# Routed expert biases: a broadcast row added on VectorE in place of a one-hot product on TensorE

## The diff under test

The one-hot rows, their product and the split biases are gone. For each slot, SyncE reads the expert's number from the table and issues a transfer that broadcasts its row of 512 biases from HBM to 128 partitions (`bb`, two buffers). VectorE adds it to the whole bank as it empties it into `ub`; ScalarE takes the gelu of the gate half in place; VectorE, which waits for that at once, multiplies the halves in place. Waits on `rup_pe` become waits on `cut_pe` or `ub_dve`, and the counts of waits on set-up work are shortened.

```diff
             b2_s = sb2("b2_s", [80, 512], F32R)
-            rb_s = sb2("rb_s", [128, 512], F32R)
+            bb = sb2("bb", [128, 2, 512])
             xg_at = here()
             xg = sb2("xg", [128, 2, 512], F32R)
             xgl = over("xgl", [128, 2, 512], low + 8192, F32R)
             xs = sb2("xs", [128, 4, 512])
-            rgl = sb2("rgl", [128, 2, 256])
-            rhb = sb2("rhb", [128, 2, 256])
...
+            def fetch_bias(j):
+                if j < NS:
+                    if j >= 2:
+                        w.wait_ge(ub_dve, j - 1)
+                    if j:
+                        w.wait_ge(d_bb, 16 * j)
+                    ex = e.value_load(tab[0:1, 0, j:j + 1], min_val=0, max_val=E - 1)
+                    e.dma_start(bb[:, j % 2, :], rb[bass.ds(ex, 1), :].to_broadcast([128, 512])).then_inc(d_bb, 16)
...
                 elif kind == "take":
                     if n == 0:
                         load(GB)
+                        for j in range(2):
+                            fetch_bias(j)
                         for j in range(2, NSLOT):
                             fetch_w(j)
+                elif kind == "rup":
+                    fetch_bias(n + 2)
...
-            w.wait_ge(d_b, 48)
-            w.wait_ge(pad_dve, 5)
+            w.wait_ge(d_b, 32)
             e.activation(b2_s[:, :], wst[0:80, 1536:2048], ACT.Copy).then_inc(b_act, 1)
-            e.activation(rb_s[0:48, :], wst[0:48, 2048:2560], ACT.Copy).then_inc(b_act, 1)
...
                 elif kind == "rup":
                     q = n % 2
-                    w.wait_ge(rup_pe, n + 1)
-                    w.wait_ge(h_dve, N1)
-                    if n >= 2:
-                        w.wait_ge(rh_dve, n - 1)
-                    e.activation(rgl[:, q, :], bank[PM.bank[step]][:, 0:256], ACT.Gelu).then_inc(rgl_act, 1)
+                    w.wait_ge(ub_dve, n + 1)
+                    e.activation(ub[:, q, 0:256], ub[:, q, 0:256], ACT.Gelu).then_inc(rgl_act, 1)
...
-            w.wait_ge(b_act, 2)
-            e.tensor_tensor(rb_s[32:48, :], wst[32:48, 2048:2560], rb_s[32:48, :], ALU.subtract).then_inc(b_dve, 1)
...
-                    e.tensor_scalar(ohs[0:16, :], ej[0:16, :], pidx[0:16, 0:1], None, ALU.is_equal).then_inc(route_dve, 1)
-                    e.tensor_scalar(ohs[32:48, :], ej[32:48, :], pidx[32:48, 0:1], None, ALU.is_equal).then_inc(route_dve, 1)
...
                 elif kind == "take":
                     q = n % 2
-                    w.wait_ge(route_dve, 5)
                     if n >= 2:
-                        w.wait_ge(rup_pe, n - 1)
-                    e.tensor_copy(ohj[0:16, q, :], ohs[0:16, n:n + 1].to_broadcast([16, 128])).then_inc(ohj_dve, 1)
-                    e.tensor_copy(ohj[32:48, q, :], ohs[32:48, n:n + 1].to_broadcast([16, 128])).then_inc(ohj_dve, 1)
+                        w.wait_ge(cut_pe, 4 * (n - 1))
...
                 elif kind == "rup":
                     q = n % 2
-                    w.wait_ge(rgl_act, n + 1)
+                    w.wait_ge(cut_pe, 4 * (n + 1))
+                    w.wait_ge(d_bb, 16 * (n + 1))
                     if n >= 2:
                         w.wait_ge(rturn_pe, n - 1)
                     else:
                         w.wait_ge(hT_hi, N1)
                         w.wait_ge(hT_lo, N1)
-                    e.tensor_tensor(rhb[:, q, :], bank[PM.bank[step]][:, 256:512], rgl[:, q, :], ALU.mult).then_inc(rh_dve, 1)
+                    e.tensor_tensor(ub[:, q, :], bank[PM.bank[step]][:, :], bb[:, q, :], ALU.add).then_inc(ub_dve, 1)
+                    w.wait_ge(rgl_act, n + 1)
+                    e.tensor_tensor(ub[:, q, 256:512], ub[:, q, 256:512], ub[:, q, 0:256], ALU.mult).then_inc(rh_dve, 1)
...
                         products(ps[:, :], 1, lambda a_, _: (xg, xgl)[a_][:, q, 128 * k:128 * k + 128],
-                                 lambda b_, _: cut[c % NCUT][:, b_, :], first=k == 0, last=False).then_inc(cut_pe, 1)
-                    w.wait_ge(ohj_dve, 2 * n + 2)
-                    w.wait_ge(b_dve, 2)
-                    e.matmul(ps[:, :], ohj[:, q, :], rb_s[:, :], start=False, stop=True).then_inc(rup_pe, 1)
+                                 lambda b_, _: cut[c % NCUT][:, b_, :], first=k == 0, last=k == 3).then_inc(cut_pe, 1)
...
-                        m = e.transpose(ps[:, k * 128:(k + 1) * 128], rhb[:, q, k * 128:(k + 1) * 128], ident[:, :])
+                        m = e.transpose(ps[:, k * 128:(k + 1) * 128], ub[:, q, 256 + k * 128:384 + k * 128], ident[:, :])
...
-    rb = np.zeros((48, 512), np.float32)
-    rb[0:16] = rb[32:48] = cat([a[S + "rgb"], a[S + "rb1"]], axis=1)
+    rb = cat([a[S + "rgb"], a[S + "rb1"]], axis=1)
```

More of the change, by code:

```diff
@@ L818, in program @@
             xs = sb2("xs", [128, 4, 512])
-            rgl = sb2("rgl", [128, 2, 256])
-            rhb = sb2("rhb", [128, 2, 256])
+            ub = sb2("ub", [128, 2, 512])
             hr = sb2("hr", [128, 2, 256])
@@ L836, in program @@
             vb = sb2("vb", [1, 168])
-            ohs = sb2("ohs", [48, 80])
-            ohj = sb2("ohj", [128, 2, 128], F32R)
-            pidx = sb2("pidx", [48, 1])
             wd = sb2("wd", [128, 2, NT, 2], I32)
@@ L883, in program @@
         d_wr, d_xr2, d_ys = sems("d_wr", NSLOT), sems("d_xr2", 4), sems("d_ys", 4)
-        take_pe, xg_act, xg_dve, ohj_dve = sem("take_pe"), sem("xg_act"), sem("xg_dve"), sem("ohj_dve")
+        take_pe, xg_act, xg_dve, d_bb = sem("take_pe"), sem("xg_act"), sem("xg_dve"), sem("d_bb")
         cut_act, cut_dve, cut_pe = sem("cut_act"), sem("cut_dve"), sem("cut_pe")
-        rup_pe, rgl_act, rh_dve = sem("rup_pe"), sem("rgl_act"), sem("rh_dve")
+        ub_dve, rgl_act, rh_dve = sem("ub_dve"), sem("rgl_act"), sem("rh_dve")
         rturn_pe, hr_act, rdown_pe, yo_act = sem("rturn_pe"), sem("hr_act"), sem("rdown_pe"), sem("yo_act")
@@ L908, in bank_free @@
                 w.wait_ge(sem_, PA.nth[(reader, *(was[1:3] if was[0] == "wo" else was[1:]))])
-        moe_read_by = {"up": h_dve, "cT": cT_act, "down": zs_dve, "take": xg_dve, "rup": rh_dve,
+        moe_read_by = {"up": h_dve, "cT": cT_act, "down": zs_dve, "take": xg_dve, "rup": ub_dve,
                        "rturn": hr_act, "rdown": yo_act}
@@ L1153, in _ @@
                     e.dma_start(wst[0:80, 1536:2048], b2k).then_inc(d_b, 16)
-                    e.dma_start(wst[0:48, 2048:2560], rb).then_inc(d_b, 16)
                 elif kind == "xtload":
@@ L1194, in fetch_w @@
                 if j < NS:
-                    w.wait_ge(route_dve, 10)
+                    w.wait_ge(route_dve, 8)
                     if j >= NSLOT:
@@ L1728, in _ @@
                             oh[:, 1, :, :].rearrange("p t e -> p (t e)"), ALU.add).then_inc(m_dve, 1)
-            e.memset(rb_s[:, :].bitcast(F32), 0.0).then_inc(pad_dve, 1)
             e.tensor_tensor(comb[:, :, :], oh[:, 0, :, :], pwb(0), ALU.mult).then_inc(dve_own, chain.up())
@@ L1748, in _ @@
                 e.memset(comb3[:, :, c:c + SH].bitcast(F32), 1.0).then_inc(comb_lo, 1)
-            w.wait_ge(b_act, 3)
+            w.wait_ge(b_act, 2)
             e.tensor_tensor(comb3[:, :, 64:64 + E], comb[:, :, :], comb3[:, :, 0:E], ALU.subtract).then_inc(comb_lo, 1)
-            e.memset(ohs[:, :], 0.0).then_inc(dve_own, chain.up())
-            e.memset(ohj[:, :, :].bitcast(F32), 0.0).then_inc(dve_own, chain.up())
             te, ta, tc, be = sm[:, 0:16], sm[:, 16:32], sm[:, 32:48], sm[:, 48:64]
@@ L1780, in route @@
                     c3 = cmp_[:, 0:512].rearrange("p (e j) -> p e j", e=E)
-                    w.wait_ge(io_pool, 6)
+                    w.wait_ge(io_pool, 4)
                     e.tensor_tensor(c3, ne.rearrange("p (e o) -> p e o", o=1).to_broadcast([128, E, 32]),
@@ L1809, in route @@
                     tend = ta
-                    w.wait_ge(io_pool, 8)
+                    w.wait_ge(io_pool, 6)
                     c3 = v3(cmp_[:, 0:1280])
@@ L1843, in route @@
                             *((dve_own, chain.up()) if k + 1 < (NSLOT + E - 2) // NSLOT + 1 else (route_dve, 1)))
-                    w.wait_ge(route_dve, 6)
+                    w.wait_ge(route_dve, 4)
                     e.tensor_copy(tab[0:1, 0, :], ej[0:1, :]).then_inc(route_dve, 1)
@@ L2009, in _ @@
             w.wait_ge(io_pool, 4)
-            e.iota(pidx[0:16, :], pattern=[[0, 1]], base=0, channel_multiplier=1,
+            e.iota(vb[0:1, 1:81], pattern=[[16, 20], [0, 4]], base=0, channel_multiplier=0,
                    allow_small_or_imprecise_dtypes=True).then_inc(io_pool, 1)
             w.wait_ge(io_pool, 5)
[L2013 to L2018, removed]
             e.iota(io[:, 0:1280], pattern=[[1, 80], [0, E]], base=0, channel_multiplier=0,
@@ L2262, in _ @@
                 elif kind == "cT":
-                    w.wait_ge(b_act, 4)
+                    w.wait_ge(b_act, 3)
                     w.wait_ge(comb_lo, 3)
```

## What the kernel has to compute

```python
B, S, D, F, E, SH, K = (2, 512, 512, 256, 16, 2, 2)   # the batch is 8 here
def _experts_all(x, g, gb, w1, b1, w2, b2):
    y = jax.nn.gelu(jnp.einsum('bsd,edf->bsef', x, g) + gb, approximate=False)
    y = y * (jnp.einsum('bsd,edf->bsef', x, w1) + b1)
    return jnp.einsum('bsef,efd->bsed', y, w2) + b2
aff = jax.nn.sigmoid(jnp.einsum('bsd,de->bse', x, wa))
topk_p, topk_i = jax.lax.top_k(aff, K)
topk_p = topk_p / jnp.sum(topk_p, axis=-1, keepdims=True)
combine = jnp.sum(jax.nn.one_hot(topk_i, E, dtype=x.dtype) * topk_p[..., None], axis=2)
routed = jnp.einsum('bsed,bse->bsd', _experts_all(x, rg, rgb, rw1, rb1, rw2, rb2), combine)
shared = jnp.sum(_experts_all(x, sg, sgb, sw1, sb1, sw2, sb2), axis=2)
return x + shared + routed
```

## Baseline

| | |
|---|---|
| median of 3 runs | 1645.6 us (1642.42 to 1649.91) |
| the profiled execution | 1642.65 us, span 1640.9 us |
| TensorE busy, whole span | 1460.4 us (89%) |
| VectorE, ScalarE, GpSimd busy | 1025.5, 979.5, 575.3 us |
| 1400 to 1500 us of the span (routed slots) | TensorE 98.17, VectorE 69.86, ScalarE 71.37, GpSimd 52.28 us busy, granted clock 1.00 |
| DMA share in 1400 to 1500 us | 0.59, 123 GB/s |

### Its profile

One profiled execution on the slowest core, in us unless ns is written; L12 is line 12 of the kernel. 1 busy time (PEld: TensorE's weight loads), 2 busy tenths in 40 slices (PEclk: granted clock), 3 DMA queues, 4 the chain that ended last, 5 costly groups with the idle time before them and its releaser, 6 DMA issues. The chain is left out here.

```text
span 1640.9 us, 24609 instructions
## 1 busy us (share of the span) xinstructions
PE 1460.4 (89%) x7003; PEld 1008.1 (61%) x7003; DVE 1025.5 (62%) x2075; ACT 979.5 (60%) x2423; POOL 575.3 (35%) x828
## 2 busy tenths in 40 slices
PE   4698899889989888998779889989999999999985
PEld 4464665556655565664348668766676666666874
DVE  4565568576776766766544562276667667675267
ACT  3676677676777866777652311166667767775243
POOL 2022232322323223232122147435555555553024
PEclk9676997989989898898779999999999999999998
DMA  5453464554655455464352639756777666664766
GB/s 164 63 91 53 92 142 95 94 136 91 155 98 121 100 108 139 81 133 96 133 186 102 238 51 191 124 138 139 226 182 179 136 167 134 136 131 63 269 224 237
DMA packets 115966, 223.15 MB, mean 136 GB/s; under 512 B 26421, under 2 KB 52614, under 8 KB 111944
## 3 DMA queue, kind: packets, MB, share of 16 engines
q1 hardware_dynamic: 96088, 180.08, 43.2%
q0 software_dynamic: 19744, 41.50, 13.4%
HBM read 219.28 MB, written 72.50 MB: 178 GB/s over the span
## 5 line engine op out<-in xcount | busy, mean ns | idle before, releaser
L1582 DVE TENSOR_REDUCE mr<-bank 128x1 f32<-128x512 f32 (+3 forms) x352 | 214.9, 632 | 113.9 <-PE bank L2158 112.2
L1334 ACT ACTIVATE bank<-bank,mr 128x384 f32<-128x384 f32 (+3 forms) x512 | 255.6, 503 | 34.8 <-DVE mr L1582 34.6
L1351 ACT ACTIVATE P<-bank 128x512 f32<-128x512 f32 x320 | 183.1, 597 | 112.8 <-PE bank L2172 111.1
L1916 DVE TENSOR_TENSOR cut<-ring,cut 128x512 fp32r<-128x512 f32 x316 | 197.2, 687 | 55.8 <-ACT cut L1463 52.2
L2087 PE MATMUL bank<-cut,xg 128*128 128x512 f32 x632 | 205.0, 406 | 14.4 <-DVE cut L1916 14.4
L2156 PE MATMUL bank<-Ks,Qs 96*128 96x384 f32 (+3 forms) x512 | 173.5, 409 | 42.9 <-ACT P L1351 18.5
L1463 ACT ACTIVATE cut<-ring 128x512 fp32r x316 | 173.6, 623 | 53.5 <-DMA ring<-in_w 48.5
L1980 POOL TENSOR_SCALAR_AFFINE_SELECT P<-P 128x256 f32<-128x256 f32 (+1 forms) x192 | 93.2, 487 | 283.7 <-ACT P L1351 281.2
L2087 PE MATMUL bank<-xt,ws 128*128 128x512 f32 x768 | 182.7, 396 | 0.8 <-DVE hb L1714 0.8
L2172 PE MATMUL bank<-Qs,Ks 98*128 98x512 f32 x320 | 154.8, 521 | 24.0 <-ACT bank L1334 11.5
L2070 POOL DMA_INDIRECT z_scratch<-wst,pl x79 | 125.9, 1594 | 135.2 <-ACT wst L1484 118.5
(11 more groups left out here) (235 smaller groups left out, 2559.4 us busy)
## 6 DMA issues: line engine op xcount, KB each, us to landing
ring<-in_w SPq DMA_DIRECT2D x79, 1024.0 KB
ring<-in_w SPq DMA_DIRECT2D x79, 512.0 KB
Qs<-st SPq DMA_DIRECT2D x192, 128.0 KB, 4.9
xt<-xt_scratch SPq DMA_DIRECT2D x32, 512.0 KB, 6.9
xt_scratch<-xt SPq DMA_DIRECT2D x30, 512.0 KB, 5.5
xin<-in_x SPq DMA_DIRECT2D x8, 1024.0 KB, 6.6
rd<-rt_scratch SPq DMA_DIRECT2D x64, 128.0 KB, 2.6
xf<-x_scratch SPq DMA_DIRECT2D x8, 1024.0 KB, 9.8
```

The lines of the kernel that those rows point to most:

```text
L1334: m = e.activation(ps[:, o * k:o * k + k], ps[:, o * k:o * k + k], ACT.Exp, scale=-1.0, bias=mr[:, G % 2, c:c + 1], accum_out=se[:, G % 2, ...
L1351: e.activation(Pt[:, p, :], bank[PA.bank[step]][:, :], ACT.Exp, scale=-1.0).then_inc(s_exp, 1)
L1582: e.tensor_reduce(mr[:, G % 2, 0:16].rearrange("p (h i) -> p h i", i=4)[:, h:h + n, i:i + 1], bank[PA.bank["max", b, p, j]][:, 0:n * k].re ...
L1916: e.tensor_tensor(cut[n % NCUT][:, 1:2, :], ring[:, bass.ds(place, 1), 512 * k:512 * k + 512], cut[n % NCUT][:, 0:1, :], ALU.subtract).the ...
```

## A guess before measuring

TensorE was taken to set the pace in the routed stage. 18 us saved, less 3.5 and 4 us, left 10.5 us, plus about 1 us for dropped setup: 1634 us predicted, range 1624 to 1645 us.

## Timing with the edit

Change in run time: +4.1%.

The kernel became slower: 1715.74 us (median of 10 runs, 1711.33 to 1724.47) against 1647.37 us for the kernel before (10 runs), a ratio of 1.0409 with a 95% interval of 1.0381 to 1.0437. That is about 68 us. The profiled execution has a span of 1703.8 us against 1640.9 us.

A forecast was written before the change was run, and what follows sets the result against it.

The forecast's parts named there:

- What the product costs: Routed stage: removing the one-hot product saves 0.23 us in each of 79 slots, 18 us, all on the path.
- The longer chain on VectorE and ScalarE does not reach TensorE: Routed slots: neither the added time (bank add 0.69 us) nor VectorE's wait for the gelu should reach TensorE.
- What the expert changes give back: Expert changes: 10 late weight loads lose 3.5 us to shorter slots and 4 us to broadcasts queued ahead of them.
- SyncE's in-order waits: Rival: SyncE's waits for broadcasts delay most weight loads by 3 us, giving back 30 us: 1658 us; slower, chance 0.08.

## Review

### Why the prediction was wrong

The main cause is the 79 broadcasts of a bias row, one per slot, in SyncE's order ahead of the weight loads and in the same queue; a second cause, the gelu behind the add, took away the slack that had hidden late weights. Four kernels show the size of each. With both causes the kernel took 1715.7 us; without the broadcasts 1672.2 us; with the gelu taken from the bank ahead of the add, broadcasts kept, 1705.8 us; without either 1641.5 us, against 1646 us for the kernel before. So the broadcasts cost 44 us beside the gelu behind the add and 64 us without it, and the gelu behind the add 10 us beside the broadcasts and 31 us without them. Added alone to the kernel before, the broadcasts cost 55 us (1699.5 us).

- **What the product costs.** Removing the one-hot product was to be worth 0.23 us a slot, 18 us in all. Right in size: with neither of the two causes the undisturbed slot went from 5.36 to 5.15 us, 0.21 us a slot, 16 us.
- **The longer chain on VectorE and ScalarE does not reach TensorE.** So it was forecast, because the returned tile is needed only after the next slot's products. This step failed. The returned tile did have nearly a slot of time, but the argument looked at that one result and not at what the engines do next in order. ScalarE cannot go past a gelu that waits for VectorE's add, the add stands behind VectorE's four cuts, and VectorE's next work waits for ScalarE's take copy behind the gelu. The ring takes 5.67 us, longer than TensorE's 5.15. It cost 0.3 us a slot, about 24 us, and a kernel with the ring but without the broadcasts was 28 us slower than the one before. The Trainium skill, "TensorE: Matmul & The Clock Gate", section "Architectural detail: the array is 16× 32×32, not 1× 128×128", calls the queues of ScalarE and VectorE strict first-in-first-out; the trace agrees: in the slot from 1405 to 1411 us the take's bank was full at 1406.8 us, and its copy stood behind the waiting gelu until 1410.11 us.
- **What the expert changes give back.** The forecast was that 3.5 us are given back for the shorter slot and 4 us for the broadcasts. This step failed in both terms. The first was too small: with neither cause, 16 us saved in the slots left a gain of 5 us, so 11 us came back, 8 of them as longer waits of TensorE for the cuts (12.0 to 20.1 us) and about 3 at the lower clock. The second was the largest miss: 55 us in the kernel before, 44 us (1715.7 - 1672.2) in the changed one, in place of 4 us. The estimate counted the bytes, 0.76 us of all DMA engines each, and the volume is in fact the smaller part: with transfers of 2 KB in place of 256 KB, 37 of the 55 us remained.
- **SyncE's in-order waits.** The strongest rival was that SyncE's waits delay most weight loads by 3 us, which gives back 30 us and makes 1658 us; being slower had a chance of 0.08. The mechanism was the right one, though its 30 us were too few. Without broadcasts a real weight load was issued about 7.4 us before ScalarE wanted it, in the changed kernel 4.3 us: the 3 us of the rival. In the kernel before it was 4.5 us, so the changed kernel's loads were hardly later than before, but nothing was left to catch up with. With the weight load issued ahead of the broadcast the kernel took 1690.0 us, 26 us less. The sum had only 0.4 us for each late load, because a broadcast was taken to be mostly over when the load is issued; but the broadcast waits for an add that the ring pushes into the next slot's products, and 2.46 us pass from its issue to the weight issue.
- **Why the parts do not add up.** The broadcasts alone cost 55 us and the ring alone 28 us, together 68 us. The readings that fit this: the longer slot gives loads more time (typically 4.3 us from issue to need in the changed kernel, about 2 us with the gelu taken from the bank), while the ring leaves no way to catch up. Before, a slot of 9.36 us was followed by two of about 4 us; in the changed kernel a slot of 9.00 us by one of 5.67 us.
- **TensorE's clock.** The prediction had no term for it. Behind the stalls the granted clock fell to its lower level, 0.50, for about 51 us in all in the changed kernel's 495 us of slots, and never in the slots of the kernel before. In the changed kernel the ring hid it: the slot behind a stall still took 5.67 us. In the kernel before with the broadcasts added, where TensorE sets the pace, TensorE was busy 21 us longer with the same products, so part of those 55 us, up to some 21, may be the clock.

How the 37 us that remain with 2 KB transfers divide between SyncE's wait for the landing, its wait for VectorE, the one more issue and the clock was not tried. The traces speak against the landing: from the full to the small transfers SyncE's waits for landings fell from 89.2 to 21.3 us and those for VectorE rose from 67.8 to 90.8 us (1080 to 1590 us), and the kernel got only 16 to 18 us faster.

### What to carry to other kernels

Before a small transfer is put on a queue's issuing engine, write down what it waits for and what stands behind it: its main cost can be the delay of the next large load and not its bytes (37 of 55 us here). Before an operation is moved between two engines that work in order, follow the chain round once, to the next slot's first use, and add it up; a ring of handovers can be longer than the busiest engine's work though neither of its engines is busy for more than 70% of the stage (VectorE 69%, ScalarE 63% from 1400 to 1500 us here). And ask of a saving where the slack is that it uses: here late weights were absorbed by engines that ran ahead, and the 16 us gained in the slots came back in large part (11 us), mostly as longer waits for weights.

### What the runs showed of the hardware

- A transfer of one row of 2 KB per slot to a single partition, under the same waits as a broadcast of 256 KB, still cost 37 us over 79 slots (1683.0 us against 1646.1 us).
- From one dynamic issue on SyncE to the next, with three register loads from a table between them, 2.44 us passed (1402.67 to 1405.11), though the issues themselves were recorded as 0.08 to 0.35 us.
- The granted clock fell to its lower level only behind stalls of TensorE in the slots. In one of them TensorE had been idle for 3.19 us, and from 1434.0 to 1436.5 us the granted clock was 0.50; a pair of 128x512 products was recorded with 1.06 us there, against 0.62 us at 1.00. Not every stall did it: one of 3.1 us at 1319 us in the changed kernel was not followed by the lower clock, and in the kernel before, whose longest such wait in the slots was 2.2 us, the clock stayed at 1.00.
- A transfer queued behind 1.5 MB of weights landed after 7.5 us in place of 3.6 us with 256 KB, and after 4.6 us in place of 1.3 us with 2 KB (medians, by semaphore events).
- The add of a 128x512 bank and a 128x512 tile took 0.68 us, the gelu of 128x256 from SBUF 0.42 us against 0.38 us from the bank.
